# The last attention steps of a fused cross-attention and FFN kernel: seven batch transposes behind the last projection, value products in column halves, two softmax steps normalised on ScalarE and VectorE

### What is the reference?

```python
def xattn(latents, context, Wq, Wk, Wv, Wo):          # latents = layernorm(x): 8 x 128 x 512
    hidden = concatenate([context, latents], axis=1)  # 256 keys of each batch
    q, k, v = latents @ Wq, hidden @ Wk, hidden @ Wv  # 32 query heads of 128, 4 key/value heads
    attn = softmax(einsum('bqhgd,bkhd->bhgqk', q, k) / sqrt(128))
    return einsum('bhgqk,bkhd->bqhgd', attn, v).reshape(b, q_len, 4096) @ Wo
x = x + xattn(layernorm(x), ctx, Wq, Wk, Wv, Wo)

def ffn(x, w_gate, w_up, w_down):                     # 512 -> 1376 -> 512
    wg, wu, wd = block_qdq_weight(w_gate), ...        # 4 bits, blocks of 32
    xq = act_qdq(x)                                   # 16 bits, one min/max over the whole tensor
    up, gate = act_qdq(xq @ wu.T), act_qdq(xq @ wg.T)
    sig = fixed_qdq(sigmoid(gate), 1 / 65536)
    return act_qdq(act_qdq(gate * sig) * up) @ wd.T
x = x + ffn(layernorm(x), w_gate, w_up, w_down)
```

### What does the change do?

The seven transposes that stood behind the value products 60 to 63 stand behind the projection of step 63, with single warming matmuls between them (5 in place of 15 before the extremes are transposed), and use four banks in turn. Their seven copies on ScalarE stand behind the last eviction. The value products, evictions and first projection matmuls of steps 61 to 63 run in two column halves, in two banks. In steps 62 and 63 GpSimd no longer normalises: ScalarE makes the upper f16 part from the exponentials in four instructions with a scale per row, and VectorE the lower part in four.

```diff
 CAP = QMAX + 0.5 - 2.0 ** -6
 SIG_TOP = 11.090339630053647
+SC, OB, YB, QB, WB = 0, 4, 5, 6, 7
 LOWEST = ((0, 4), (4, 8), (8, FT))
 XQ_PIECES = [(0, 0, 256), (0, 256, 512)] + [(c, 0, 512) for c in range(1, HC)] + [(c, 512, 1024) for c in range(HC)]
 OQ_PIECES = [(0, 0, 2), (0, 2, 5), (0, 5, FT)] + [(b, *span) for b in range(1, B) for span in ((0, 5), (5, FT))]
-X2_AT = {60: (0, 1), 61: (2, 3), 62: (4, 5), 63: (6,)}
+HALVED = STEPS - 3
+DIRECT = STEPS - 2
 EXT_AT = {51: 0, 53: 1, 55: 2, 57: 3, 61: 4, 62: 5, 63: 6}
 EARLY = 4
...
 
     return tuple(v for v, s in enumerate(SLOT_OF) if s + stage == slot)
+
+
+def o_parts(t):
+
+    if t < HALVED:
+        return ((0, 512, OB, t + 1),)
+    return tuple((256 * i, 256 * i + 256, (OB, QB)[i], HALVED + 2 * (t - HALVED) + i + 1) for i in range(2))
 
 
...
         psums = small("psums", [P, 2, 4])
         rsum = small("rsum", [P, 2, 4])
+        rscaled = small("rscaled", [P, 2, 4])
         mhalf = small("mhalf", [P, B])
         bn = small("bn", [P, B, 6])
...
         psum = stack.enter_context(nc.psum_tensor("bank", [P, 8, 512], F32))
         banks = [psum[:, i, :] for i in range(8)]
-        SC, OB, YB, QB, WB = 0, 4, 5, 6, 7
+
+        def X2_BANK(b):
+
+            return (QB, WB, SC + 2, SC + 3)[b % 4]
 
         def UP_BANK(n):
...
         nraw_out = sem("nraw_out")
         sc_mm, max_out, exp_out, rsum_out, norm_out = (sem(n) for n in ("sc_mm", "max_out", "exp_out", "rsum_out", "norm_out"))
+        recip_out, p_hi_head = sem("recip_out"), sem("p_hi_head")
         p_hi, p_lo, pt_loaded = sem("p_hi"), sem("p_lo"), [sem("pt_loaded0"), sem("pt_loaded1")]
         pt_lo_loaded = [sem("pt_lo_loaded0"), sem("pt_lo_loaded1")]
...
             def turn_p(t):
 
-                sp.wait_ge(p_hi, t + 1)
+                if t < DIRECT:
+                    sp.wait_ge(p_hi, t + 1)
+                else:
+                    sp.wait_ge(p_hi_head, 4 * (t - DIRECT) + 4)
                 sp.dma_start_transpose(pt_s[:, t % 2, 0].rearrange("p c (h t) -> p (c h) t", h=4),
                                        p_16[:, t % 2, 0]).then_inc(pt_loaded[t % 2], 16)
...
                     pe.wait_ge(kv_free, 35)
                 pe.wait_ge(pt_loaded[t % 2], 16 * (t // 2 + 1))
-                for n, (i, r) in enumerate(((0, 0), (1, 0), (0, 1))):
-                    if n == 2:
-                        pe.wait_ge(pt_lo_loaded[t % 2], 16 * (t // 2 + 1))
-                    for c in range(2):
-                        mm = nc.tensor.matmul(banks[OB][:, :], kv[:, g + 1, 2 + i, (c * B + b) * P:(c * B + b + 1) * P],
-                                              pt_s[:, t % 2, r, c, :], start=c == 0 and n == 0, stop=c == 1 and n == 2)
-                mm.then_inc(pv_mm, 1)
+                if t == HALVED:
+                    pe.wait_ge(q_lo, STEPS)
+                for at, to, bank, _ in o_parts(t):
+                    for n, (i, r) in enumerate(((0, 0), (1, 0), (0, 1))):
+                        if n == 2 and at == 0:
+                            pe.wait_ge(pt_lo_loaded[t % 2], 16 * (t // 2 + 1))
+                        for c in range(2):
+                            mm = nc.tensor.matmul(banks[bank][:, at:to], kv[:, g + 1, 2 + i, (c * B + b) * P:(c * B + b + 1) * P],
+                                                  pt_s[:, t % 2, r, c, at:to], start=c == 0 and n == 0, stop=c == 1 and n == 2)
+                    mm.then_inc(pv_mm, 1)
 
             def project(t):
...
                 if hq == 0 and t >= 2:
                     pe.wait_ge(y_add, t // 2)
-                pe.wait_ge(o_hi, t + 1)
-                for hh in range(4):
-                    for r in range(2):
-                        nc.tensor.matmul(banks[YB][:, :], o_s[:, 0, hh * P:(hh + 1) * P], wo_s[:, par, r, hq * 4 + hh, :],
-                                         start=hq == 0 and hh == 0 and r == 0, stop=False)
-                pe.wait_ge(o_lo, t + 1)
+                for at, to, _, count in o_parts(t):
+                    pe.wait_ge(o_hi, count)
+                    for hh in range(at // P, to // P):
+                        for r in range(2):
+                            nc.tensor.matmul(banks[YB][:, :], o_s[:, 0, hh * P:(hh + 1) * P], wo_s[:, par, r, hq * 4 + hh, :],
+                                             start=hq == 0 and hh == 0 and r == 0, stop=False)
+                pe.wait_ge(o_lo, o_parts(t)[-1][3])
                 for hh in range(4):
                     mm = nc.tensor.matmul(banks[YB][:, :], o_s[:, 1, hh * P:(hh + 1) * P], wo_s[:, par, 0, hq * 4 + hh, :],
...
                     pe.wait_ge(ident_set, 2)
                 pe.wait_ge(ln2_out, b + 1)
-                if b >= 2:
-                    pe.wait_ge(x2_copied, b - 1)
+                if b >= 4:
+                    pe.wait_ge(x2_copied, b - 3)
                 for c in range(HC):
-                    mm = nc.tensor.transpose(banks[QB + b % 2][:, c * P:(c + 1) * P], xln2[:, b, c * P:(c + 1) * P], ident[:, :])
+                    mm = nc.tensor.transpose(banks[X2_BANK(b)][:, c * P:(c + 1) * P], xln2[:, b, c * P:(c + 1) * P], ident[:, :])
                 mm.then_inc(x2_mm, 1)
 
...
                 if f < STEPS:
                     q_second(f)
-                for b in X2_AT.get(t, ()):
-                    transpose_x2(b)
             project(STEPS - 1)
-            keep_warm(15)
+            for b in range(B - 1):
+                transpose_x2(b)
+                if b % 2 == 1:
+                    keep_warm(1)
+            keep_warm(1)
 
             pe.wait_ge(worst_out, 1)
...
                                          accum_out=psums[:, t % 2, hh:hh + 1]).then_inc(exp_out, 1)
 
+            def p_upper_direct(t):
+                act.wait_ge(rsum_out, t + 1)
+                for hh in range(4):
+                    nc.scalar.activation(p_16[:, t % 2, 0, :].rearrange("p (c h t) -> p c h t", c=2, h=4)[:, :, hh, :],
+                                         p_s[:, t % 2, :, hh, :], ACT.Identity,
+                                         scale=rscaled[:, t % 2, hh:hh + 1]).then_inc(p_hi_head, 1)
+
             def p_upper(t):
+                if t >= DIRECT:
+                    return p_upper_direct(t)
                 act.wait_ge(norm_out, t + 1)
                 hi(p_16[:, t % 2, 0, :], p_s[:, t % 2].rearrange("p c h t -> p (c h t)"), 1.0).then_inc(p_hi, 1)
...
             def copy_x2(b):
                 act.wait_ge(x2_mm, b + 1)
-                nc.scalar.activation(x2t[:, :, b * P:(b + 1) * P], banks[QB + b % 2][:, :].rearrange("p (c t) -> p c t", c=HC),
+                nc.scalar.activation(x2t[:, :, b * P:(b + 1) * P], banks[X2_BANK(b)][:, :].rearrange("p (c t) -> p c t", c=HC),
                                      ACT.Copy, scale=1.0).then_inc(x2_copied, 1)
 
...
                 if t + AHEAD < STEPS:
                     exps(t + AHEAD)
-                act.wait_ge(pv_mm, t + 1)
                 if t >= 1:
                     act.wait_ge(wo_mm, t)
-                hi(o_s[:, 0, :], banks[OB][:, :], HEAD_OUT).then_inc(o_hi, 1)
+                for at, to, bank, count in o_parts(t):
+                    act.wait_ge(pv_mm, count)
+                    hi(o_s[:, 0, at:to], banks[bank][:, at:to], HEAD_OUT).then_inc(o_hi, 1)
                 if f < STEPS:
                     q_upper(f)
-                for b in X2_AT.get(t, ()):
-                    copy_x2(b)
-            copy_x2(B - 1)
+            for b in range(B):
+                copy_x2(b)
 
             def rounded(dst, src, q):
...
                 nc.vector.tensor_scalar(nmax[:, :], nraw[:, :], SCORE, None, ALU.mult).then_inc(max_out, 1)
 
+            def p_lower_direct(t):
+                lower, upper = (p_16[:, t % 2, r, :].rearrange("p (c h t) -> p c h t", c=2, h=4) for r in (1, 0))
+                for hh in range(4):
+                    dve.wait_ge(p_hi_head, 4 * (t - DIRECT) + hh + 1)
+                    part = nc.vector.scalar_tensor_tensor(out=lower[:, :, hh, :], in0=p_s[:, t % 2, :, hh, :],
+                                                          scalar=rscaled[:, t % 2, hh:hh + 1], in1=upper[:, :, hh, :],
+                                                          op0=ALU.mult, op1=ALU.subtract)
+                part.then_inc(p_lo, 1)
+
             def p_lower(t):
+                if t >= DIRECT:
+                    return p_lower_direct(t)
                 dve.wait_ge(p_hi, t + 1)
                 lo(p_16[:, t % 2, 1, :], p_s[:, t % 2].rearrange("p c h t -> p (c h t)"), p_16[:, t % 2, 0, :], 1.0).then_inc(p_lo, 1)
...
             def reciprocals(t):
                 dve.wait_ge(exp_out, 4 * t + 4)
-                nc.vector.reciprocal(rsum[:, t % 2, :], psums[:, t % 2, :]).then_inc(rsum_out, 1)
+                if t < DIRECT:
+                    nc.vector.reciprocal(rsum[:, t % 2, :], psums[:, t % 2, :]).then_inc(rsum_out, 1)
+                    return
+                nc.vector.reciprocal(rsum[:, t % 2, :], psums[:, t % 2, :]).then_inc(recip_out, 1)
```

(9 more changed lines are left out.)

### Where does the old version spend its time?

The page is one execution under the profiler, slowest core; times in us unless marked ns, Lnnn a source line. Parts: engine busy times, 40 slices in busy tenths (PEclk is TensorE's granted clock), DMA queues, the critical chain, the costliest instruction groups (busy, mean ns, idle before and its releaser), DMA issues.

```text
span 812.3 us, 12692 instructions
## 1 busy us (share of the span) xinstructions
PE 775.2 (95%) x4771; PEld 467.4 (58%) x4771; DVE 600.5 (74%) x1110; ACT 433.2 (53%) x941; POOL 242.5 (30%) x374
## 2 busy tenths in 40 slices
PE   9999999999999999999999999999999999931998
PEld 3446476666666666666666666666544444420445
DVE  6976568788777888768788777888886559989431
ACT  5545446555566655656655555555640029782910
POOL 0720323456334266343446434344300000000000
PEclk9999999999999999999999999999999999975999
DMA  8643145665556657456666557897861000000011
GB/s 316 143 137 117 42 100 133 156 143 144 104 118 156 156 131 156 105 117 130 175 130 153 117 104 135 154 192 141 154 124 24 1 0 1 1 0 0 27 40 39
DMA packets 214092, 87.60 MB, mean 108 GB/s; under 512 B 180880, under 2 KB 197520, under 8 KB 214032
## 3 DMA queue, kind: packets, MB, share of 16 engines
q1 hardware_dynamic: 214032, 86.80, 47.4%
HBM read 31.72 MB, written 10.75 MB: 52 GB/s over the span
## 4 chain that ended last, share of the span: by engine, by line
PE 80%; DVE 9%; POOL 3%; DMA 3%; ACT 2%; issue 1%; SPq 1%; DVEq 0%; ACTq 0%; POOLq 0%
PE bank L342 21%; PE bank L452 13%; PE bank L520 12%; PE bank L436 10%; PE bank L422 10%; PE bank L589 7%; PE bank L456 6%; DVE arena L783 3%; DVE stats L1133 1%; DVE arena L1123 1%; POOL arena L1210 1%; DMA arena<-in_ctx_t 1%; ACT arena L597 1%; POOL arena L1166 1%; DMA arena<-in_wo 1%
## 5 line engine op out<-in xcount | busy, mean ns | idle before, releaser
L342 PE MATMUL bank<-arena 128*128 128x256 f16 (+1 forms) x1872 | 260.1, 292 | 0.8 <-DVE arena L783 0.8
L342 PEld LDWEIGHTS bank<-arena 128*128 128x128 f16 x1872 | 183.0, 98 | 83.0 <-DVE arena L783 1.3
L1166 POOL TENSOR_SCALAR arena<-arena,rsum 128x256 f32<-128x256 f32 x256 | 133.2, 520 | 298.1 <-DVE rsum L842 283.9
L783 DVE SCALAR_TENSOR_TENSOR arena<-bank,arena 128x512 f16<-128x512 f32 x160 | 109.7, 689 | 110.7 <-ACT arena L597 110.4
L783 DVE SCALAR_TENSOR_TENSOR arena<-arena 128x512 f16<-128x512 f32 (+4 forms) x198 | 171.9, 881 | 19.7 <-ACT arena L597 19.2
L597 ACT ACTIVATE arena<-bank 128x512 f16<-128x512 f32 x160 | 94.5, 596 | 155.1 <-PE bank L436 95.1
L597 ACT ACTIVATE arena<-arena 128x512 f16<-128x512 f32 (+4 forms) x173 | 135.3, 807 | 49.6 <-POOL arena L1166 15.5
L640 ACT ACTIVATE arena<-bank,nmax 128x256 f32<-128x256 f32 x256 | 117.6, 471 | 48.6 <-DVE nmax L834 48.6
L452 PE MATMUL bank<-arena 128*128 128x512 f16 x512 | 121.0, 379 | 0.7 <-ACT arena L597 0.7
L520 PE MATMUL bank<-arena 128*128 128x512 f16 x507 | 109.8, 379 | 0.2 <-DVE stats L1064 0.2
L422 PE MATMUL bank<-arena 128*128 128x256 f16 x768 | 94.3, 273 | 0.0
(11 more groups left out here) (102 smaller groups left out, 505.9 us busy)
## 6 DMA issues: line engine op xcount, KB each, us to landing
arena<-in_w_units SPq DMA_DIRECT2D x33, 256.0 KB, 3.2
w_ready<-arena SPq DMA_DIRECT2D x33, 256.0 KB, 3.2
arena<-in_wq SPq DMA_DIRECT2D x32, 256.0 KB, 3.3
arena<-in_wo SPq DMA_DIRECT2D x32, 256.0 KB, 3.4
arena<-arena SPq DMA_TRANSPOSE x136, 3.0
arena<-in_x SPq DMA_DIRECT2D x2, 1024.0 KB, 11.3
out<-arena SPq DMA_DIRECT2D x7, 256.0 KB, 2.0
arena<-in_wk SPq DMA_DIRECT2D x4, 256.0 KB, 4.9
```

The source lines that it names most:

```text
L342: last = nc.tensor.matmul(bank, a(i, c), b(j, c), start=start and c == 0 and n == 0, stop=stop and c == chunks - 1 and n == 2)
L783: return nc.vector.scalar_tensor_tensor(out=dst, in0=src, scalar=scale, in1=part, op0=ALU.mult, op1=ALU.subtract)
L1166: done = nc.gpsimd.tensor_scalar(p_s[:, t % 2, :, hh, :], p_s[:, t % 2, :, hh, :], rsum[:, t % 2, hh:hh + 1], P_SCALE, ALU.mult, ALU.mult)
```

### How fast was the old version?

| | |
|---|---|
| median of 3 runs | 813.41 us (813.39 to 814.5) |
| span of the profiled execution | 812.3 us |
| busy: PE / DVE / ACT / POOL | 775.2 / 600.5 / 433.2 / 242.5 us |
| chain that ended last: PE / DVE / POOL / DMA / ACT | 80 / 9 / 3 / 3 / 2% |
| PE L467 (transposes), eight matmuls, in the chain | 0.87 us |
| 580 to 585 us: PE, DVE, ACT, POOL busy | 5.00, 3.95, 4.10, 1.91 us of 5 |
| 595 to 600 us: PE, DVE, ACT, POOL busy | 3.87, 4.29, 0.00, 0.55 us of 5 |

### Faster or slower?

The edit hardly moved the run time (-0.2%).

The changed kernel took 812.59 us (median of 11 runs, 811.47 to 813.52), the kernel before 814.24 us beside it (11 runs, 813.01 to 814.92). The ratio is 0.998, 95% interval 0.9972 to 0.9987: 1.1 to 2.3 us to the better, 1.65 us by the medians. One thing in the text of the change is wrong: between the seven moved batches and the transposes of the extremes stand four warming matmuls, not five.

A forecast was written before the change was run, and what follows sets the result against it. TensorE was taken to bound the kernel from 576 us to the last projection's end, then VectorE for 3.67 us. Terms: -3.7 + 1.1 + 0.35 = -2.25 us, giving 811.2 us, range 810.3 to 812.7.

The forecast's parts named there:

- Faster by over 0.2%: Whole kernel: the outcome of a time more than 0.2% below the kernel before, chance 0.68.
- TensorE bounds the stretch before the change: From 576 us to the last projection's end: TensorE's pieces follow one another, broken only by one 0.60 us eviction.
- Seven batches are worth 3.05 us: TensorE's path: moving seven transpose batches away saves 3.05 us, scaled from two batches costing 0.87 us.
- the hidden eviction of value product 63: Step 63: with column halves this eviction hides under the second half, worth 0.65 us more.
- Projection 61 has to wait for ScalarE's exponentials: Step 61: ScalarE is busy until 581.91, so projection 61 starts near 582.2, giving back about 1.1 us.
- Then TensorE runs on to the end: After projection 61 up to the last projection's end: the sum counted no further wait of TensorE.
- VectorE's lateness for the additions: Strongest way to slower: short instructions and half evictions delay VectorE, extremes come over 2 us later; about 814.0 us.
- The shorter softmax keeps P of step 63 ahead of its value product: Step 63: dropping GpSimd's 2.13 us readies P for a value product 1.7 us earlier; removes no time itself.
- Behind the last projection the transposes delay the extremes by 0.2 to 0.5 us: After the last projection: transposes and five warming matmuls take at most 4.2 us against VectorE's 3.67 us.

### Why was the prediction right in direction and somewhat too large?

The kernel was forecast at 811.2 us, 2.2 us under the 813.41 us that was known of the kernel before, and took 812.59 us against 814.24 us measured beside it: 1.65 us less, interval 1.1 to 2.3 us. The forecast time lies 1.4 us too low: 0.8 us of that is the kernel before, which came out higher in more runs, and 0.6 us the size of the gain. "Faster by over 0.2%" had the largest chance; the ratio of 0.998 lies on that bound and its interval on both sides, so the runs do not decide it. The time lies inside the range of 810.3 to 812.7 us, near its upper end.

The main cause of the measured gain: between value product 60 and the last addition into y, where TensorE set the end before the change, the stretch fell from 19.74 us to 18.26 us (18.40 us in a second profile). Seven batches of transposes left it, and the other two parts, the column halves and the direct softmax steps (normalised on ScalarE and VectorE instead of GpSimd), removed waits that would have filled their room. Neither does it by itself. With the transposes alone moved the stretch took 19.52 us and the time was 0.9998 of before; with the halves and the direct steps and the transposes left between the value products it took 19.30 us and 0.9995; with all three 18.26 us and 0.998. Apart the two gain 0.22 and 0.44 us, 0.66 us in sum; together they gain 1.3 to 1.5 us. With the moved transposes and the halves alone it took 19.02 us, with the moved transposes and the direct steps alone 19.50 us: the direct steps pay only beside the halves.

Point by point:

- *TensorE bounds the stretch before the change.* Right: the chain of waits before is TensorE without a break but for one eviction. After the change it is not; the chain goes through VectorE and ScalarE up to projection 62. The Trainium skill's "Perfetto Trace Analysis", section "Optimization Strategies", advises that when the matmul engine stands idle for others, one should optimise the engines that block the critical path. The trace agrees: 1.2 us of reductions taken from VectorE shortened the stretch by another 0.5 to 0.6 us with TensorE's work unchanged.
- *Seven batches are worth 3.05 us, the hidden eviction of value product 63 another 0.65 us, together 3.7 us.* Somewhat too large, since the two overlap. The seventh batch ran while ScalarE evicted value product 63, and the chain of waits before lists only six batches. From the start of value product 63 to that of projection 63 TensorE took 2.15 us, 0.85 us beyond the 1.30 us of its matmuls; the forecast counted 0.44 + 0.65 = 1.09 us in it. After the change 0.05 us of it are left. The other six batches took 0.87, 0.87 and 0.95 us from start to start. So 2.69 + 0.80 = 3.49 us left the path, 0.2 us less than forecast. That is the first term that was mis-sized.
- *Projection 61 has to wait for ScalarE's exponentials, which gives back 1.1 us.* The wait is right (the two times that the forecast gave for it, 581.3 and 582.2 us, make only 0.9 us): beyond the 1.30 us of its matmuls there were 1.19 us from the start of value product 61 to that of projection 61 (581.76 - 579.27 - 1.30), in the second profile 1.13 us. Inside them TensorE also waited for the DMA transpose of the lower part of P 61, 0.4 us and 0.7 us in the second profile, which the sum had not listed. It need not have cost anything: in both profiles ScalarE went from the last exponentials straight to the evictions that projection 61 waits for.
- *Then TensorE runs on to the end.* This step failed. Projection 62 waited 0.65 us (586.31 - 584.36 - 1.30; 0.69 us in the second profile) until VectorE had added step 61 into y, because the extremes of batch 4 and the lower part of P 63 stand ahead of that addition in VectorE's order. Before the change the same addition, from 586.62 to 587.30, ended 0.6 us after TensorE was through with value product 62 (586.73), and two batches of transposes hid it. The prediction had named VectorE's lateness for the additions only as a way to 814 us; it cost part of the gain instead. With the two reductions for batch 4 left out (1.2 us of VectorE work) the gap fell to 0.15 us, the stretch to 17.79 us, and the kernel took 811.9 us.
- *The shorter softmax keeps P of step 63 ahead of its value product, which comes 1.7 us earlier; it takes off no time itself, but without it the gain would be lost.* The mechanism was wrong. Value product 63 came 0.7 us earlier (14.11 us into the stretch, 14.79 us before) and waited for no DMA, but with GpSimd normalising again it waited for none either. What the shorter softmax does is to bring the addition of step 61 forward: with GpSimd normalising, projection 62 waited 1.04 instead of 0.48 us for it, by the timeline, and the stretch took 19.02 us, so about half of the gain stayed. That holds only with the column halves. Without them whole evictions (0.60 us) held up all three projections, by 0.94, 0.84 and 0.75 us, and the shorter softmax gained nothing (19.50 against 19.52 us).
- *Behind the last projection the transposes delay the extremes by 0.2 to 0.5 us.* They delayed nothing: 3.74 us from the addition to the transposes of the extremes, 3.73 us before. TensorE was through with seven batches and four warming matmuls just as VectorE's statistics ended. Five warming matmuls had been counted; the fifth, at 0.23 us, would by estimate have delayed the extremes by 0.2 us. ScalarE's seven copies ended 2.6 us before the first rounding.

With those terms: -3.49 + 1.19 + 0.65 = -1.65 us, against -1.48 us in the trace; of the rest, 0.07 us lie in the scores behind value product 60 and 0.08 us in projection 62, both a little longer than before. The forecast sum was -3.7 + 1.1 + 0.35 = -2.25 us, 0.77 us more. The missed wait is the largest part of that with 0.65 us; the overlap makes 0.21 us, the wait for the exponentials 0.09 us and the rest 0.17 us, and the delay that did not come took back 0.35 us. So part of the closeness is luck: two errors cancel in part.

What stays open: the times can't rank the kernels that differ by less than about 0.7 us; for those the order rests on the stretch, one profile each except for the changed kernel, whose two differ by 0.14 us. Neither the halves alone nor the direct steps alone were run with the transposes left in place. A different order on VectorE, with the addition of step 61 ahead of the lower P of step 63, was not tried.

### What carries over to other kernels?

Work that fills an engine's waits is worth little when it moves away: before counting its duration as a gain, walk down each other engine's order and see what the next instruction on the path would wait for, here an eviction on ScalarE and an addition on VectorE two steps back. Count overlapping pieces once: the chain of waits lists only the batches that lay on the path. And judge a change in parts and together: moving the transposes was worth 0.2 us, to which the direct softmax steps alone added 0.0 us, the column halves alone 0.5 us, and both together 1.1 to 1.3 us. To compare two profiles, measure one stretch between two points that both have: here the spans differed by 2.9 us, the changed steps by 1.5 us.

### What did the runs show of the hardware?

- Ten warming matmuls of 512 columns after 29.6 us of waiting took 4.43, 3.73, 4.21, 3.87, 4.20, 4.42, 3.79 and 4.42 us in eight profiles, at the same place of the program behind the same wait; two profiles of one and the same kernel gave 3.73 and 4.21 us. The granted clock was 0.50 (1.2 GHz) when they began. In the profile with 3.73 us they began at 745.82, and the granted clock was 0.65 between 748 and 749 us and 1.00 (2.4 GHz) from then on; in the one of the kernel before, with 4.43 us, they began at 747.90, and it was 0.50 until 752, 0.64 between 752 and 753 us and 1.00 behind that. So 0.7 us of a difference of two spans can be the clock's return to 2.4 GHz. The Trainium skill's "TensorE: Matmul & The Clock Gate", section "What's actually happening", says that the transition point varies since the gate's window runs free of the kernel; the trace agrees that it varies, with 0.7 us between the extremes of the ten matmuls, and why it does no run here shows. From the last addition into y to the end of the span the profiles took 216.2 to 217.7 us; the shortest had a granted clock of 0.69 between 750 and 751 us, 2.6 to 3.6 us after the first of the ten, the longest 0.67 between 752 and 753 us, 5.1 to 6.1 us after it.
- Four VectorE instructions of 256 columns took 1.67 us where one of 1,024 took 1.23 us, 0.15 us for each instruction more (the four also take their factor from a column with one value per row, the one a constant). The Trainium skill's "VectorE: DVE Perf Modes", section "The TRN2 errata", has a fixed term of about 150 cycles for each instruction at 0.96 GHz, by estimate 0.16 us; the trace agrees.
